# Experts, tables and zeros of a two-layer kernel loaded by ScalarE's queue, each in one transfer, instead of by SyncE's in pieces

**Profiler page.** The page is one execution under the profiler, slowest core; times in us unless marked ns, Lnnn a source line. Parts: engine busy times, 40 slices in busy tenths (PEclk is TensorE's granted clock), DMA queues, the critical chain, the costliest instruction groups (busy, mean ns, idle before and its releaser), DMA issues.

```text
span 207.3 us, 3734 instructions; the slowest of 8 cores (200.9 to 207.3 us)
## 1 busy us (share of the span) xinstructions
PE 177.3 (86%) x1279; PEld 123.3 (59%) x1279; DVE 140.0 (68%) x388; ACT 99.2 (48%) x213; POOL 65.9 (32%) x102
## 2 busy tenths in 40 slices
PE   6499569659889799999999999999994499899980
PEld 2265123312333256569866878999883488799970
DVE  3347997754898985778966583664776777657345
ACT  0348854335876856685434466122212027464531
POOL 5905866461676213623022010000301126400520
PEclk9759959955999999999999999999999579999998
DMA  5969799575422344000400000000000001401111
GB/s 107 270 204 195 122 206 308 167 201 149 115 67 103 121 120 123 1 3 1 121 0 3 0 0 3 2 0 3 2 0 0 0 0 54 127 25 31 35 28 51
DMA packets 9041, 15.89 MB, mean 77 GB/s; under 512 B 1048, under 2 KB 7168, under 8 KB 8768
## 3 DMA queue, kind: packets, MB, share of 16 engines
q1 hardware_dynamic: 8768, 15.15, 27.4%
q0 software_dynamic: 256, 0.52, 0.9%
HBM read 12.28 MB, written 3.39 MB: 76 GB/s over the span
## 4 chain that ended last, share of the span: by engine, by line
PE 66%; DVE 12%; DMA 8%; ACT 5%; issue 4%; POOL 3%; SPq 0%; POOLq 0%; ACTq 0%
PE ps L752 14%; PE ps L772 7%; PE ps L597 7%; PE ps L582 4%; PE ps L882 4%; DVE mx L1161 3%; PE ps L875 3%; DMA m_scratch<-mpart 3%; PE ps L564 3%; ACT pr L942 2%; DVE xc L1257 2%; PE ps L512 2%; PE ps L678 2%; PE ps L530 2%; PE ps L693 2%
## 5 line engine op out<-in xcount | busy, mean ns | idle before, releaser
L1161 DVE TENSOR_REDUCE mx<-ps 128x1 f32<-128x512 f32 x64 | 39.6, 677 | 5.7 <-PE ps L564 5.6
L942 ACT ACTIVATE pr<-ps 128x512 f32<-128x512 f32 x64 | 33.8, 606 | 14.5 <-PE ps L582 14.3
L752 PE MATMUL ps<-h,tab_b 128*128 128x256 f32 x128 | 31.7, 384 | 0.0
L752 PEld LDWEIGHTS ps<-h,tab_b 128*128 128x128 f32 x128 | 22.8, 190 | 4.0 <-issue 1.8
L582 PE MATMUL ps<-qx,kx 64*128 64x256 bf16 x128 | 14.1, 293 | 5.3 <-DMA qx<-m_scratch 3.8
L597 PE MATMUL ps<-pr,vext 128*9 128x256 f32 x256 | 17.7, 395 | 0.1
L564 PE MATMUL ps<-kx,qx 64*128 64x512 bf16 x64 | 13.8, 447 | 4.6 <-ACT qx L922 3.8
L772 PEld LDWEIGHTS ps<-tab_b,hids 128*128 128x128 f32 x128 | 16.4, 192 | 1.0 <-issue 0.2
L772 PE MATMUL ps<-tab_b,hids 128*128 128x128 f32 x128 | 16.8, 276 | 0.0
L1081 ACT ACTIVATE pr<-ps,tab_c 128x128 f32<-128x128 f32 x32 | 9.2, 369 | 10.5 <-PE ps L875 10.5
L1042 ACT ACTIVATE xbc<-ps 128x512 f32<-128x512 f32 x8 | 4.8, 598 | 17.4 <-PE ps L752 17.4
(11 more groups left out here) (280 smaller groups left out, 368.4 us busy)
## 6 DMA issues: line engine op xcount, KB each, us to landing
tab_c<-pack_c SPq DMA_DIRECT2D x7, 600.5 KB
tab_b<-pack_b SPq DMA_DIRECT2D x1, 3072.0 KB, 17.2
tab_a<-pack_a SPq DMA_DIRECT2D x1, 1308.0 KB, 9.7
qk_scratch<-pr SPq DMA_DIRECT2D x3, 256.0 KB, 4.7
xs_scratch<-still SPq DMA_DIRECT2D x1, 704.0 KB, 6.3
tab_c<-pack_c SPq DMA_DIRECT2D x1, 600.0 KB
ys_scratch<-pr SPq DMA_DIRECT2D x8, 64.0 KB, 1.8
qx<-qk_scratch SPq DMA_DIRECT2D x2, 240.0 KB, 4.4
```

The costliest lines, as they stand in the source:

```text
L752: ins = mmul(to[:, c * TH:(c + 1) * TH], chunk(w, 2 * e + c), h3[:, h * TH:(h + 1) * TH], start=True, stop=True)
L942: A(pr[:, slot_of(v, 2 * pl + r), :], bank(("score", n, r))[:, :], ACT.Exp, scale=float(DH) ** -0.5).then_inc(S["ex"], 1)
L1161: V.tensor_reduce(mx[:, G, c:c + 1], bank(("max", n, r))[:, :], AX.X, ALU.max).then_inc(S["mx"], 1)
```

**Timings so far.**

- median of 3 runs: 209.09 us (207.32, 209.09, 225.25)
- the profiled execution: 209.11 us; its slowest core spans 207.3 us, the eight cores 200.9 to 207.3 us
- TensorE (PE) busy: 177.3 us (86%)
- VectorE (DVE) busy: 140.0 us (68%)
- ScalarE (ACT) busy: 99.2 us (48%)
- GpSimd (POOL) busy: 65.9 us (32%)
- SyncE's and ScalarE's DMA queues: 15.15 MB in 8768 packets, all of SyncE's
- chain that ended last: PE 66%, DVE 12%, DMA 8%, ACT 5%

**Task.**

```python
# layer 0
xn = layernorm(x)
s = mamba_block(xn)          # mamba-2 (in_proj, conv, scan over the tokens, out_proj) and an MLP, with norms and residuals
h = xn + attention(rmsnorm(xn))          # 16 heads of 8
h = h + moe(rmsnorm(h))                  # 8 experts of 256, the best 2 of each token
x = x + s * silu(h)
# layer 1
xn = layernorm(x)
s = linear_attention(xn)                 # q, k of unit length, (q k^T / n ** sigmoid(m)) v, no softmax
g = silu(routed_ffn(xn))                 # each token to the expert with the nearest of 8 centroids
x = x + s * g

def attention(x):
    scores = jnp.einsum('bqhd,bkhd->bhqk', q, k) * scale
    probs = jax.nn.softmax(scores, axis=-1)
    out = jnp.einsum('bhqk,bkhd->bqhd', probs, v).reshape(B, S, H)
    return out @ wo.T
def moe(x):
    for e in range(8):
        h = jax.nn.silu(xf @ w1[e].T) * (xf @ w3[e].T)
        out = out + h @ w2[e].T * we[:, None]
```

**Change tried.** The load of layer 0's experts, of layer 1's tables (now one transfer of 4.8 MB instead of eight), of the small bias table `b2t` and the store of the zeros leave SyncE's queue. ScalarE issues all four, one behind the other, ahead of its part of the first group's maxima. The waits on the tables count two transfers instead of nine.

```diff
@@ -88,8 +88,6 @@
 2345601236045123604152306472135064210364521306542301654235740162354016230516243051624350162430516243051243065214
 3056214305621430562143056214305621430562135632405312640531264053126053124"""
 O_BANK = 7
-
-CP = -(-sum(PACK_C.values()) // NM)
 
 
 FRONT = 6
@@ -465,8 +463,6 @@
                     at = HROWS * h
                     to = (qx, kx)[n][at:at + KROWS, NPE:NP, :]
                     sp.dma_start(to, src[h][:, NPE:NP, :]).then_inc(S["qk_load"], 16)
-            sp.dma_start(tabs["b"][:, :], pack_b).then_inc(loaded["b"], 16)
-
             for G in range(NM):
                 H, p2 = divmod(G, NG)
                 own_t, first_h = slice(TH * H, TH * (H + 1)), GH * p2
@@ -479,16 +475,6 @@
                 for r in range(2):
                     sp.dma_start(qx[HROWS * r + KROWS:HROWS * r + MROWS, 2 * p2:2 * p2 + 2, own_t],
                                  m_dram[H, :, first_h + r:first_h + r + 3:2]).then_inc(S["m_load"], 16)
-
-                own = slice(G * CP, min((G + 1) * CP, sum(PACK_C.values())))
-                sp.dma_start(tabs["c"][:, own], pack_c[:, own]).then_inc(loaded["c"], 16)
-                if G == 0:
-                    sp.dma_start(b2t[:, :], b2).then_inc(loaded["c"], 16)
-
-                    sp.wait_ge(s_set["ones"], 2)
-                    sp.dma_start(xs_dram.rearrange("(b p) d -> p b d", p=P),
-                                 still[:, :].bitcast(F32)[:, 0:D].rearrange("p (b d) -> p b d", b=1).broadcast_to([P, NB, D])
-                                 ).then_inc(S["xs_zero"], 16)
 
             sp.wait_ge(S["xs_store"], 16 * NT)
             xs_src = xs_dram.rearrange("(b p) d -> p b d", p=P)
@@ -740,7 +726,7 @@
                 elif step == "tables":
 
                     pe.wait_ge(S["wc"], 1)
-                    pe.wait_ge(loaded["c"], 16 * (NM + 1))
+                    pe.wait_ge(loaded["c"], 16 * 2)
                     to = bank_free("wc")
                     mmul(to[:, 0:3 * D], mm[:, :], C["wqkv"], start=True, stop=True)
                     mmul(to[:, 3 * D:3 * D + E], mm[:, :], C["centT"], start=True, stop=True).then_inc(S["wc_ps"], 1)
@@ -922,6 +908,15 @@
                 A(qx[:, p, :], bank(("spread", p, 0))[:, :], ACT.Copy).then_inc(S["sp_q"], 1)
 
             def first_part(G):
+                if G == 0:
+
+                    act.dma_start(tabs["b"][:, :], pack_b).then_inc(loaded["b"], 16)
+                    act.dma_start(tabs["c"][:, :], pack_c).then_inc(loaded["c"], 16)
+                    act.dma_start(b2t[:, :], b2).then_inc(loaded["c"], 16)
+                    act.wait_ge(s_set["ones"], 2)
+                    act.dma_start(xs_dram.rearrange("(b p) d -> p b d", p=P),
+                                  still[:, :].bitcast(F32)[:, 0:D].rearrange("p (b d) -> p b d", b=1).broadcast_to([P, NB, D])
+                                  ).then_inc(S["xs_zero"], 16)
                 act.wait_ge(S["tr_mx"], G + 1)
                 if G:
                     act.wait_ge(S["m_store"], 16 * G)
@@ -1024,7 +1019,7 @@
                     A(h2[:, :], bank("norm 2")[:, :], ACT.Identity, scale=C["ln2w"], bias=C["ln2b"]
                       ).then_inc(S["h2"], 1)
                 elif step == "tables":
-                    act.wait_ge(loaded["c"], 16 * (NM + 1))
+                    act.wait_ge(loaded["c"], 16 * 2)
                     A(mtmp[:, 0:1], C["mcol"], ACT.Exp, scale=-1.0).then_inc(s_set["exps"], 1)
                     act.wait_ge(s_set["scal"], 1)
                     A(mtmp[:, 3:4], mtmp[:, 2:3], ACT.Exp, scale=-float(np.log(T))).then_inc(s_set["scal"], 1)
@@ -1321,7 +1316,7 @@
 
                     dve.wait_ge(s_set["ones"], 4)
                     V.scalar_tensor_tensor(mm[:, :], ones[:, :], -1.0 / D, ident, ALU.mult, ALU.add).then_inc(S["wc"], 1)
-                    dve.wait_ge(loaded["c"], 16 * (NM + 1))
+                    dve.wait_ge(loaded["c"], 16 * 2)
                     dve.wait_ge(s_set["exps"], 2)
                     link(V.tensor_scalar(mtmp[:, 1:2], mtmp[:, 0:1], 1.0, None, ALU.add))
                     V.reciprocal(mtmp[:, 2:3], mtmp[:, 1:2]).then_inc(s_set["scal"], 1)
```

**Outcome.** New time over old: 1.089, so slower.

The kernel after took 226.33 and 227.17 us in its undisturbed runs, against 207.32 and 209.09 before: ratio 1.089, 95% interval 1.067 to 1.111, so 9% slower.

The account below looks back on a forecast made before the run. It took the kernel from 33 us on to hang on the maxima's round trip through SyncE's queue: 209.1 - 1 (clock and first store) + 2 (slower small transfers over five groups) = 210 us, range 205 to 216.

Parts of the forecast that it names:

- the price of a small transfer beside a large one: First group's round trip: 3 us a small transfer instead of 1.4 to 2, first scores at 43.2 us against 43.6.
- The issues on ScalarE: Ahead of ScalarE's first part of the maxima: four issues, some 0.4 us each, store out near 36.6 us, 1.6 later.
- The later groups: Round trips beside the second queue, busy until about 75 us: 0 to 1 us lost in each of five groups, some 2 in all.
- The clock: TensorE's clock, at its lower level after the first wait: 1 us won by the clock and the first store together.
- The gain that was looked for: First group's 6 KB store, no longer behind the experts' load: 5.43 us before, about 1.36 alone; 1 us won with the clock.

**Why the prediction was wrong.**

**The main cause of the measured outcome.** The softmax maxima of the first of eight groups go to memory in a store of 6 KB and come back in two loads of 3 KB before TensorE may compute that group's scores. The change set off 8.8 MB of weights, tables and zeros on ScalarE's queue at the very moment (31 to 33.5 us) when SyncE's queue had to carry these maxima to memory and back, and TensorE soon has nothing else to do without them. On the mean of eight cores the store, issued 2.3 us later, took 8.1 us instead of 3.9, and from there to the first scores it was 15.2 us instead of 2.2: 2.3 + 4.2 + 13.0 = 19.5 us, which is the shift of the first scores (40.5 to 60.0) and all but 0.2 us of the growth of the mean span (203.3 to 223.0). From the first scores to the end the mean is 162.7 us before, 162.9 after, and 163.0 to 163.5 in all six variants. The time is made ahead of the first scores and nowhere else; the kernel went from 207.3 and 209.1 us to 226.3 and 227.2.

**Where the step failed: the price of a small transfer beside a large one.** The place was right: the round trip of the maxima sets the start of the scores, a second queue shares the same engines, and small transfers wait among its rows. The prediction then took one row of 24 KB, 1.7 us, on top of a lone transfer and called it 3 us for the store and 3 for the load; it called the first scores 43.2 us, "almost nothing is won". Measured on core 7 they were 8.6 and 14.6 us, and the scores began at 60.87. Counted in rows (an estimate): at 315 GB/s the share of one of the sixteen DMA engines is 19.7 GB/s, 24.6 KB are 1.25 us, and 8.6 us are some seven rows; at 302 GB/s 38.4 KB are 2.0 us, and 14.6 us are again some seven. A transfer of 6 KB is not one piece but 24 rows of 256 bytes, and the load two transfers of rows of 512 bytes; seven waits instead of one would do it, but that count is worked out, not seen.

Another reading of the kernel after fits it as well, that a small transfer waits until the large one under way is through. On the eight cores the store ended between 1.5 us before and 0.6 us after the experts' landing (on core 7 46.30 against 46.09 us). The first scores began 2.1 to 2.8 us before the landing of the zeros, which follow the tables and take 2.4 us at 302 GB/s (an estimate), so about when the tables were through. It is no general rule: with rows of half the length the first scores began 5.3 to 9.3 us before the zeros' landing. But it would have priced both transfers here, at 8 and 15 us, where one row gave 3 and 3.

**What the wait goes by.** It was not the transfer's share of an engine: with each table in four transfers of 32 partitions, two rows an engine in each, store and load took 13.5 and 17.7 us. It was not the bytes ahead alone: with each table in two transfers of half the row length, the same bytes at no lower a rate, the load took 10.0 us instead of 15.2. And it was not the row length alone: with only the experts on the second queue, 3 KB rows instead of 24.6 KB brought the store from 8.7 to 6.5 us, where a lone one takes 1.4. A part that a loaded set of engines costs with short rows too (store 5 to 6.5 us), and a part that grows with the rows (load 4.8, 10.0 and 15.2 us at 3, 19 and 38 KB of the tables, though the first of these met the end of the backlog), are the account that fits best; it is argued from single points, and slower large transfers (203 to 205 GB/s, in the run of four) lengthen both. How turns are shared on an engine stays open. The Trainium skill (DMA: Bandwidth & Descriptors, section "Queues, rings and completion order") says that each engine goes round between the queues packet by packet, a packet being some 9 to 17 descriptors. Waits that last for several rows agree; that two rows an engine in a transfer didn't shorten them speaks against a turn that passes at a transfer's end.

**Which transfers cost it.** With the experts alone moved, the kernel took 212.2 to 212.5 us, 3.5 us over before: they hold up the store (8.7 us) and are nearly through when the load goes out (0.5 to 1.9 us before their landing), which takes 2.2 us as before. With the tables cut into eight slices again, one a group, still on ScalarE's queue, it took 217.9 to 218.5, and the load took 4.0 us instead of 15.2. So the tables' single transfer of 4.9 MB is the largest part, 11 to 13 us of the 19.5 by the load's time: it was in flight through the whole load, where before a slice of 0.6 MB went out only behind each load.

**The issues on ScalarE.** The prediction put 1.6 us for four issues ahead of its part of the maxima. The store went out 2.8 us later on core 7, the zeros' issue alone being 1.54: under-sized by 1.2 us. Cut otherwise, the same bytes cost far more there: with both tables in rows of 3 KB, ScalarE stood 18 us in its issues.

**The later groups.** The prediction spread its loss over five groups at 0 to 1 us each and had the second queue busy until 75 us at 226 GB/s (its own 38 us from 33.5 end at 71.5). The engines moved 302 to 315 GB/s and were done at 63.4 us (core 7, the zeros' landing, issued 34.63, 28.8 us), 2.6 us behind the first scores; the second group's store hid in the first's wait, and the third's took 2.3 us on core 7, about what it took before (2.1). All of the loss fell on the first group, which had no other work to cover it.

**The clock.** The hoped-for gain of 1 us from a clock that stays high went the other way, as TensorE idled 16.2 us and its granted clock was 0.50, 1.2 GHz, from 46 to 58 us. But the rest of the kernel, 163 us, is the same with and without the longer hole, so the lower clock around it is no term of its own. The clock was not full in all of the rest before, either: its page has 5 and 7 in slices 32 and 33 (161 to 171 us), and the kernel after has a 5 there too, in slice 33 of its own.

```profile
PEclk9759959955999999999999999999999579999998
```

**What the change gave.** The gain that was looked for, a store that no longer stands behind the experts on its own queue, was worth at most the 2.5 us by which the mean store before (3.9) is over a lone one (1.4). It was not had: beside the experts on the other queue, with nothing else moved, the store took 8.7 us. The Trainium skill (DMA: Bandwidth & Descriptors, section "Issuing engines are not separate DMA queues") says that transfers started by different engines interleave on the same 16 DMA engines and only issue time is saved; the trace agrees, and here even the issue time was lost, since ScalarE was on the path.

**What to carry to other kernels.**

Before moving a bulk load to a second queue, look at which small transfers a stalled engine waits for while it is in flight, and price each of them at many rows, up to the rest of the large transfer that it meets, not at one row: here 8 and 15 us for a few KB, against 1.4 for a lone store and 2.2 for the load before. A bulk load that queues ahead of one small store costs that store once; one that runs beside a store and a load costs both, so put it, or a slice of it, behind the small round trip, as the kernel before does with the tables' slices (whole tables behind it were not tried). And count an issue on an engine that is on the path by what is already in its queue: it can be 0.4 us or 8.

**What the runs showed of the hardware that was not expected.**

- An issue blocked its engine when much was queued ahead of it in short rows: two issues of 2.3 MB in 3 KB rows took 7.78 us together behind 3.1 MB of the same kind, one of 0.4 MB 7.37 us behind those, and one of 0.6 MB took 8.67 us behind 3.1 MB in long rows and 1408 rows of 512 bytes, where an issue on a free queue takes 0.3 to 0.4.
- Transfers of 32 partitions each, whole rows, all 16 engines busy, ran at 203 to 205 GB/s on core 7; the same rows in transfers of 128 partitions at 302 to 315. The Trainium skill (SBUF — State Buffer, section "Door 1: The DMA port swizzle") has the rate depend on how many of the 16 ports the partitions reach. Its table has 189 GB/s for the eight ports of partitions 0 to 31 and 328 for all 16, at 1 MiB; that is 0.58 of the rate, and the trace has 0.65 to 0.67.
- Shorter rows for 3.1 MB, one transfer in 24.6 KB rows or two in 3 KB, left the round trip of two small transfers beside them at 10.9 and 10.3 us.
